# Mask buffers of a graph softmax moved from PSUM to SBUF

## What was changed

The tile `f_masks`, two buffers of 8x80 float32 values for each partition, is no longer a view of the PSUM tensor `half_banks` but a view of the SBUF tensor `work`: its first 1280 elements, which nothing else uses in this stage. The instructions and their order stay; VectorE writes the masks there and reads them back twice, and ScalarE reads them twice and writes them once. `f_iota` and `f_v` stay in PSUM.

```diff
--- before.py
+++ after.py
@@ -253,7 +253,7 @@
         ranks = low_banks[:, 0:1024].rearrange("p (h c) -> p h c", h=2)[:, :, 0:HW]
         totals = low_banks[:, 1024:2048].rearrange("p (h c) -> p h c", h=2)[:, :, 0:HW]
         iota_ps = banks[7][:, 0:P]
-        f_masks = half_banks[:, 0:2 * G * W].rearrange("p (s g n) -> p s g n", s=2, g=G)
+        f_masks = f_big(0)
         f_iota = half_banks[:, 1536:1536 + W]
         f_v = half_banks[:, 1536 + P:1536 + P + TW - 1]
 
```

## The program it belongs to

```python
z_src = z[src]
z_dst = z[dst]
ex = e @ W_edge.T
...
att = jnp.where(a > 0, a, SLOPE * a)
m = jax.ops.segment_max(att, dst, num_segments=N)
expv = jnp.exp(att - m[dst])
denom = jax.ops.segment_sum(expv, dst, num_segments=N)
w = expv / denom[dst]
ez = ex @ W_e2n.T
msg = w[:, None] * (z_src + ez)
return jax.ops.segment_sum(msg, dst, num_segments=N)
```

## The kernel as it stood

| | value |
|---|---|
| time, median of 3 runs | 4248.74 us (4248.61 to 4250.97) |
| profiled execution: its time, its span | 4249.32 us, 4247.4 us |
| busy: PE, DVE, ACT, POOL | 2252.3, 3020.5, 2174.5, 3009.4 us |
| POOL's share of the chain that ended last | 52% |
| "issue" in that chain | 20% |
| 2150 to 4247 us: POOL busy | 1484.98 us |
| 2150 to 4247 us: granted TensorE clock | 0.52 |
| 2150 to 4247 us: share of the DMA engines | 0.25 |

### Its profile

One profiled execution on the slowest core, in us unless ns is written; L12 is line 12 of the kernel. 1 busy time (PEld: TensorE's weight loads), 2 busy tenths in 40 slices (PEclk: granted clock), 3 DMA queues, 4 the chain that ended last, 5 costly groups with the idle time before them and its releaser, 6 DMA issues.

```text
span 4247.4 us, 58494 instructions
## 1 busy us (share of the span) xinstructions
PE 2252.3 (53%) x12305; PEld 1811.8 (43%) x12306; DVE 3020.5 (71%) x9197; ACT 2174.5 (51%) x9095; POOL 3009.4 (71%) x3151
## 2 busy tenths in 40 slices
PE   4566656776788787889885333233232332332332
PEld 1344544555666666768765222222222222222221
DVE  8775556666677787878666877777777777777776
ACT  2778787787777777742652433333333333333332
POOL 5777777777777777777107777777777777777773
PEclk9665565555555565655897555555555555555555
DMA  8653333333444444545411222222222222222222
GB/s 232 160 148 100 89 84 78 92 87 86 93 100 93 95 107 97 113 98 113 83 34 29 38 36 36 36 36 36 36 36 36 36 36 36 35 36 36 35 36 80
DMA packets 726919, 308.40 MB, mean 73 GB/s; under 512 B 661869, under 2 KB 662029, under 8 KB 726480
## 3 DMA queue, kind: packets, MB, share of 16 engines
q1 hardware_dynamic: 612608, 160.26, 19.3%
q0 software_dynamic: 100032, 105.80, 12.5%
q10 hardware_dynamic: 13968, 39.17, 2.8%
HBM read 206.21 MB, written 98.73 MB: 72 GB/s over the span
## 4 chain that ended last, share of the span: by engine, by line
POOL 52%; issue 20%; PE 11%; DVE 7%; DMA 4%; ACT 4%; DVEq 1%; SPq 0%; POOLq 0%; ACTq 0%
POOL zg L650 32%; POOL sorted_dram L622 20%; PE half_banks L1002 5%; DMA z_sb<-sorted_dram 3%; DVE work L1386 1%; PE half_banks L1020 1%; ACT z_sb L714 1%; DMA sorted_dram<-ea_sb,idx 1%; PE half_banks L1170 1%; ACT ohp L730 1%; ACT ohj L732 1%; DVE oh_all L1299 1%; ACT half_banks L849 1%; PE half_banks L1105 1%; DVEq L1375 0%
## 5 line engine op out<-in xcount | busy, mean ns | idle before, releaser
L622 POOL DMA_INDIRECT sorted_dram<-ea_sb,idx x1563 | 1517.1, 971 | 500.5 <-issue 463.2
L650 POOL DMA_INDIRECT zg<-z_dram,idx x1563 | 1484.7, 950 | 523.4 <-issue 523.1
L1002 PE MATMUL half_banks<-z_sb,zg 128*128 128x65 f32 x4280 | 928.0, 394 | 394.7 <-DVE work L1386 387.6
L1002 PEld LDWEIGHTS half_banks<-z_sb,zg 128*128 128x128 f32 x4280 | 880.3, 304 | 563.2 <-DVE zg L1399 555.6
L849 ACT ACTIVATE half_banks<-half_banks,f_s 128x80 f32<-128x80 f32 x1568 | 357.5, 316 | 896.8 <-DVE half_banks L1772 896.8
L1184 PE MATMUL low_banks<-ident,f_max 80*128 80x80 f32 x196 | 77.3, 394 | 1127.6 <-DVE f_max L1828 1127.6
L714 ACT ACTIVATE z_sb<-z_sb 128x98 f32<-128x98 f32 x1560 | 418.2, 270 | 398.8 <-DVE z_sb L1317 398.7
L1190 PE MATMUL low_banks<-zg,work 128*80 128x68 f32 x3136 | 470.7, 345 | 197.0 <-ACT work L864 197.0
L730 ACT ACTIVATE ohp<-trow,zg 128x128 bf16<-128x128 f32 x1568 | 476.8, 386 | 190.3 <-PE half_banks L980 182.4
L1386 DVE TENSOR_TENSOR work<-work,half_banks 128x65 f32 x2140 | 460.7, 215 | 120.2 <-PE half_banks L1002 47.3
L1184 PEld LDWEIGHTS low_banks<-ident,f_max 80*128 80x128 f32 x196 | 35.6, 182 | 1194.2 <-DVE f_max L1828 1194.2
(11 more groups left out here) (304 smaller groups left out, 3567.8 us busy)
## 6 DMA issues: line engine op xcount, KB each, us to landing
z_sb<-sorted_dram SPq DMA_DIRECT2D x592, 132.0 KB
ea_sb<-in_edge_attr_dram SPq DMA_DIRECT2D x195, 256.0 KB
sorted_dram<-ea_sb,idx POOLq DMA_INDIRECT x1563
zg<-z_dram,idx POOLq DMA_INDIRECT x1563
sorted_dram<-big_b ACTq DMA_DIRECT2D x4, 3333.0 KB, 15.6
sorted_dram<-big_b ACTq DMA_DIRECT2D x4, 3069.0 KB, 12.8
f_t<-t_dram SPq DMA_DIRECT2D x196, 40.0 KB, 3.0
sorted_dram<-big_b ACTq DMA_DIRECT2D x4, 1353.0 KB, 10.9
```

What stands on the lines that cost most here:

```text
L622: g_.indirect_dma_start(out=sorted_dram[BUF[c]][:, :], out_offset=bass.IndirectOffsetOnAxis(ap=idx[0:n, m % 4, g:g + 1], axis=0), in_=ea_s ...
L650: g_.indirect_dma_start(out=zg[0:n, s, g, 0:ZW + 1], out_offset=None, in_=z_dram[:, :], in_offset=bass.IndirectOffsetOnAxis(ap=idx[0:n, s, ...
L1002: ins = t_.matmul(banks[4 + n % 2][:, u * AW:(u + 1) * AW], oh_step[:, n % 2, u, :], es_sb[:, n % 4, u, 0:AW], start=True, stop=True)
```

## Timing with the edit

New time over old: 1.0076, so slower.

The changed kernel took 4282.92 us (median of 8 runs, 4279.66 to 4284.28), the kernel before 4249.86 us beside it: a ratio of 1.0076, 95% interval 1.0065 to 1.0087. That is 33 us slower, or 0.17 us for each of the 196 steps.

The account below looks back on a forecast made before the run. GpSimd's gathers were taken to bound the softmax stage. Holds at a random phase gave 108 us (4357 us), fixed places 20 us (4269) or, shifted, 147 us (4396); expecting a mixture, it predicted 4345 us, range 4264 to 4410.

Parts of the forecast that it names:

- GpSimd is the bound and VectorE is not: Softmax stage: a gather starts every 1.25 us, eight per step; VectorE waits 197 us in all for gathers to land.
- No gain from SBUF itself: Softmax stage: whatever VectorE and ScalarE save per operation on SBUF only lengthens VectorE's wait; counted as nothing.
- Two SBUF inputs hold an indirect DMA: Softmax gathers: one that starts under a VectorE operation with two SBUF inputs seems to wait for that operation's end.
- The first operation's hold of about 0.1 us a step: Add of the running maxima: it covers a gather's start and ends 0.27 us after it; 20 us lost, 4269 us.
- The second operation's term: Leaky maximum: no hold if it stays between gather starts, 0.75 us a step if shifted over one; a mixture expected.
- random phase: Both VectorE operations in the softmax stage: each holds the next gather 0.28 us, two a step; 108 us, 4357 us.
- no hold by the leaky maximum (4269 us): Softmax stage: both operations keep their places, the leaky maximum fitting between two gather starts; 20 us lost in all.
- 0.75 us a step (4396 us): Softmax stage: a shift of some tenths puts the leaky maximum over a gather's start; 147 us lost.
- the sign of the shift: Leaky maximum: the prediction named a shift of some tenths over a gather's start, without saying earlier or later.

Follow-up runs that it names:

- The first part alone: The kernel before, but the comparison writes to SBUF, so only the add of the running maxima reads two SBUF inputs; ratio 1.0042.

## Looking back

### Why the prediction was right in its mechanism and wrong in its size

**The main cause.** The change made two VectorE operations on the masks, the add of the running maxima and, later in the step, the leaky maximum (0.82 us each), read both inputs from SBUF. Such an operation holds GpSimd's indirect DMA if it is already running when that instruction starts and runs on for more than 0.12 us; the instruction then ends 0.82 us after the operation. GpSimd sets the pace of the softmax stage, so the holds reach the end whole: it was busy 33.1 us longer in the stage, and the kernel took 33 us more (ratio 1.0076). With the masks still in SBUF but one input of each operation in PSUM, the gathers took 944 ns as before and the kernel 1.0004 of its time, though both operations lay over a gather's start in three steps of four.

**GpSimd is the bound and VectorE is not: right.** One gather started every 1.25 us, and VectorE waited for landings before and after. Over seven kernels the time followed GpSimd's busy time in the stage: 1485 us at 1.0004, 1508 at 1.0042, 1511 at 1.0057, 1518 at 1.0076 and 1519 at 1.0078, 1543 at 1.0140, 1550 at 1.0155.

**No gain from SBUF itself: right, and on ScalarE it was a loss.** VectorE's three operations on the masks became 0, 7 and 8 ns shorter. ScalarE's adds went from 316 to 348 ns, and eight of them from 1.82 to 2.12 us. The Trainium skill, page "ScalarE: Activation LUTs", section "Step-by-step: what each stage is for", says that ScalarE writes PSUM with less latency than SBUF. The runs agree: the same copy of 128x640 values out of SBUF took 736 ns into SBUF and 707 ns into PSUM. The place of the input counts as much: into SBUF it took 703 ns from PSUM and 736 ns from SBUF. The 0.3 us cost nothing directly, but it moved the leaky maximum.

**Two SBUF inputs hold an indirect DMA: right.** The prediction took it from one 6.69 us subtraction in the first half of the trace, which stretched one instruction to 6.96 us. The Trainium skill, page "SBUF — State Buffer", section "Who interferes with whom", says that such an operation contends with a GpSimd instruction that reads SBUF, which these gathers do for their indices. It adds, as an inference, that tensor_tensor holds up no descriptor generation; the 6.96 us beside a tensor_tensor say otherwise for an indirect DMA, and the measurement decides.

**The first operation's hold of about 0.1 us a step: right.** It measured 0.124 us a step, 24.4 us, and the operation lay where it lay before the change.

**The second operation's term: here the step failed.** The prediction took a hold of 0.28 us for each operation at a random phase (4357 us), weighed it against no hold by the leaky maximum (4269 us) and 0.75 us a step (4396 us), and named 4345 us, 96 us of loss where 33 came. The term for the leaky maximum was mis-sized, at 0.28 us a step or more: it measured 0.034 us a step, 6.7 us in all. The time lay inside the range of 4264 to 4410 us, near its lower end.

The operation did move: it began 2.96 us after the end of the first one instead of 2.63, nearly all of it ScalarE's 0.3 us. But a later start pushed its end over the start of the *next* gather, not its start over that of the one before. It ended 0.16 us after that start, 0.04 us past the 0.12 us that cost nothing. Two shifts made that up. In the step read before the change it ended 0.02 us ahead of the next gather's start; ScalarE moved it about 0.33 us later, and the first hold moved the gathers 0.13 us later under it. A nearly full hold needed the other direction: the operation began 0.41 us after a gather's start in that step, and in the runs only operations that began at least 0.045 us ahead of a start held anything, so it had to come more than 0.45 us earlier. Nothing in the rows showed ScalarE getting that much faster; the sign of the shift was not worked out. The largest hold by either operation in any run was 0.65 us.

A random phase was also the wrong middle: gathers start at a fixed beat, and in most steps both operations stand at fixed places in it. And its 0.28 us left out what the prediction's own row showed: the stretched instruction ended 0.84 us after the operation, 0.10 us less than a free gather takes, and with that taken off each hold the random phase comes to about 84 us instead of 108 (an estimate from these rows). Moving the end of the leaky maximum 0.22 us further (one more ScalarE operation ahead of it) raised the ratio to 1.0155 and its hold to 0.23 us a step.

**Why the places are fixed.** It is not the landing of a gather alone that fixes them. A VectorE operation of 0.32 us put ahead of the small one on 8 values that makes f_dloc changed nothing (1.0078); put behind it, it raised the ratio to 1.0140. The small one ended where the running gather ended in 128 of 196 steps of the changed kernel and in 166 with the operation put ahead, and what follows starts from there. The first hold then sets the place of the second: with one input of the first operation put back in PSUM the second held 0.13 us a step instead of 0.034 and the kernel took 1.0057; with one input of the second put back instead it took 1.0042. The two parts add to more than the whole, 1.0099 against 1.0076. The first part alone had the hold in fewer steps (139 against 171), and there the small operation ended with the running gather in fewer steps too (97 against 128); why is not shown.

### What to carry to other kernels

Where GpSimd issues indirect DMAs back to back and sets the pace, keep one input of each long VectorE operation in PSUM. That VectorE has slack doesn't help, since what counts is whether such an operation is running when a gather starts, and how long it runs on. When two engines each run to a fixed beat, don't price their collision with a random phase: take the offsets from the timeline, add what the change does to each link of the chain with its sign, and look which end of the operation comes over a start.

### What the runs showed of the hardware that was not expected

- An indirect DMA is sensitive only near its start. A VectorE operation with two SBUF inputs that ended 0.09 us after its start left it at 0.94 us, one that ended 0.14 us after it stretched it by 0.02 us, and one that began 0.6 us into a gather neither stretched it nor took longer itself (0.94 and 0.83 us). Seven that began 0.002 to 0.043 us ahead of a start, and so covered it almost whole, held nothing; the closest one that held began 0.045 us ahead and held it for 0.65 us. A held gather ended 0.82 us after the operation (3003.87 to 3004.69 us).
- The other way round, a VectorE operation on 8 values took 380 ns in the median and 219 at the least, and ended with the running gather in about two steps of three. It reads one SBUF tensor and one SBUF value for each partition, and writes SBUF. The Trainium skill, page "SBUF — State Buffer", section "Who interferes with whom", lists tensor_scalar among the operations that can take the port pair shared with GpSimd; the row agrees with that, but no run here put its output into PSUM to test it.
- A float32 operation of ScalarE on 128x80 took 32 ns longer from SBUF to SBUF than from PSUM to PSUM (348 and 316 ns), a copy on 128x640 took about 30 ns less with either its input or its output in PSUM (703 and 707 ns against 736), and a VectorE operation on 128x640 took at most 8 ns less with the masks in SBUF.
